# Routed rows sent to memory over two stages from two buffers, a fourth weight tile, and the last batch's routing drawn together

## The diff under test

- `hrow` and `slot` become two buffers each, used by batches in turn (`par`), and `sent` becomes two semaphores. In an ordinary stage four single sends stand at places 21, 23, 26 and 29, and the other four at places 1, 3, 7 and 11 of the next stage. Stages 5 and 7, in which the table of a part of the tiles is made, send all eight themselves: stage 5 in pairs at 21, 23, 25 and 27 with `pace` one output later than before (6, 7, 8 in place of 5, 6, 7), stage 7 singly at places 14 to 20 and one behind tile 50.
- POOL's spread_2 moves from place 30 to the front of place 29.
- Four `wtile` buffers; DVE copies weights three tiles ahead (AHEAD = 3).
- Tiles 0 to 28 stand at places 3 to 31 of stage 6, tiles 29 to 49 at places 0 to 20 of stage 7.
- In stage 7 the routing's functions stand at earlier places (`SOONER`) on all engines.
- `lexp` is written in `lshift`'s place, and `at_end` lies in a weight tile.

The diff, cut to its core (the repeated `hrow` and `slot` with an index are left out):

```diff
-XT, YT, WT = 6, 4, 3
+XT, YT, WT = 6, 4, 4
...
-        AHEAD = 2
+        AHEAD = 3
...
-        tiles_at = {B - 2: {3 + q: (q,) for q in range(26)}, B - 1: {2 + q: (26 + q,) for q in range(24)}}
+        tiles_at = {B - 2: {3 + q: (q,) for q in range(29)}, B - 1: {q: (29 + q,) for q in range(21)}}
...
+        SOONER = {5: 4, 6: 5, 7: 6, 8: 7, 11: 8, 12: 9, 13: 10, 15: 11, 16: 11, 18: 12, 19: 13, 20: 13, 21: 14,
+                  24: 15, 26: 16}
...
-                    pool.wait_ge(sent, SENDS * nxt)
+                    if not (isinstance(nxt, int) and nxt < 2):
+                        pool.wait_ge(sent[1 - it.par], SENDS * (it.turn + it.par))
...
+                at_once = isinstance(b, int) and b in (FIRST - 1, B - 1)
...
+                if not (isinstance(b, int) and (b < 1 or b == FIRST)):
+
+                    for q, n in ((1, 4), (3, 5), (7, 6), (11, 7)):
+                        if it.ffn and q > 1:
+                            work[q].append(lambda q=q: pace((q + 1) // 4))
+                        earlier_sends(q, n)
...
-                    for n in range(NT):
-                        if n:
-                            work[21 + 2 * n].append(lambda n=n: pace((5, 5, 6, 7)[n]))
-                        work[21 + 2 * n].append(lambda n=n: send_rows(n))
+                    if at_once and it.ffn:
+                        for n in range(NT):
+                            if n:
+                                work[21 + 2 * n].append(lambda n=n: pace(4 + n + (n > 0)))
+                            own_sends(21 + 2 * n, 2 * n, 2 * n + 1)
+                    elif at_once:
+                        for n in range(7):
+                            own_sends(14 + n, n)
+                    else:
+                        for n, q in enumerate((21, 23, 26, 29)):
+                            if n:
+                                work[q].append(lambda n=n: pace(5 + n))
+                            own_sends(q, n)
...
-                    work[30].append(spread_2)
+                    work[29].insert(0, spread_2)
...
             for j in rest_tiles:
                 send_tile(j)
+                if j == rest_tiles[0]:
+                    send_rows(B - 1, (B - 1) % 2, (7,))
```

More of the change, by code:

```diff
@@ L1075, in program_experts @@
         xh_f = sb("xh_f", [P, NT, D])
-        hrow = sb("hrow", [P, 2, NT, ROW])
+        hrow = [sb(f"hrow{i}", [P, 2, NT, ROW]) for i in range(2)]
         hT_f = sb("hT_f", [P, T])
@@ L1079, in program_experts @@
         lshift = sb("lshift", [P, NT, E])
-        lexp = sb("lexp", [P, NT, E])
+        lexp = lshift
         lsum = sb("lsum", [P, NT])
@@ L1099, in program_experts @@
         weighed = sb("weighed", [P, 2, NT, E])
-        slot = sb("slot", [P, 2, NT], I32)
+        slot = [sb(f"slot{i}", [P, 2, NT], I32) for i in range(2)]
         sh = sb("sh", [P, NT, D])
@@ L1277, in store @@
                              ).then_inc(stored[m % 2], 16)
-            sp.wait_ge(sent, SENDS * FIRST)
+            for i in range(2):
+                sp.wait_ge(sent[i], SENDS * FIRST // 2)
             sp.wait_ge(table_ready, 1)
@@ L1286, in _ @@
             gate_rows(gate_end[:], 5, 2, gate_end_in)
-            sp.wait_ge(sent, SENDS * B)
+            for i in range(2):
+                sp.wait_ge(sent[i], SENDS * B // 2)
             sp.wait_ge(table_ready, 2)
@@ L1351, in send_tile, with send_rows @@
                 ).then_inc(y_sent[j % YT], 16)
+            def send_rows(bb, par, some):
+                pool.wait_ge(slot_ready, bb + 1)
+                pool.wait_ge(row_ready, bb + 1)
+                settle(pool)
+                for n in some:
+                    k, t = n // NT, n % NT
+                    nc.gpsimd.indirect_dma_start(
+                        out=scratch["rows"].ap(),
+                        out_offset=bass.IndirectOffsetOnAxis(ap=slot[par][:, k, t:t + 1], axis=0),
+                        in_=hrow[par][:, k, t, :], in_offset=None).then_inc(sent[par], 16)
             def iteration(it):
@@ L1819, in find_slots @@
                     dve.wait_ge(slot_step, 3 * b + 3)
[L1820 removed]
+                    if not (isinstance(b, int) and b < 2):
+                        dve.wait_ge(sent[it.par], SENDS * it.turn)
                     with nc.allow_low_precision(reason="one whole number and seven zeros are added"):
[L1822 removed]
+                        nc.vector.tensor_reduce(slot[it.par][:], placed[:], AX.X, ALU.add).then_inc(slot_ready, 1)
                     nc.vector.tensor_reduce(newly[:], picked_b[:].rearrange("p t e -> p e t"), AX.X, ALU.add
```

56 lines of the change are left out of this document (27 added, 29 removed).

## What the kernel has to compute

```python
probs = jax.nn.softmax(flat @ gate_W, axis=-1)
topk_w, topk_idx = jax.lax.top_k(probs, TOP_K)          # TOP_K = 2
topk_w = topk_w / topk_w.sum(axis=-1, keepdims=True)
combine = (jax.nn.one_hot(topk_idx, n_exp) * topk_w[..., None]).sum(axis=1)
out = 0.5 * gelu(flat @ shared_W + shared_b)
for e in range(n_exp):
    h = gelu(flat @ W1[e] + b1[e])
    out = out + combine[:, e:e + 1] * (h @ W2[e] + b2[e])
out = layernorm(out) * gamma + beta
x = x + gb * out
```

## Baseline

| what | value |
|---|---|
| median of 3 runs | 1144.57 us (1140.25 to 1152.52) |
| the profiled execution | 1143.6 us |
| its span, first to last instruction | 1141.9 us |
| mean granted clock of PE, as a share of 2.4 GHz | 0.912 |
| busy in the span: PE, DVE, ACT, POOL | 942.1, 761.7, 588.6, 456.9 us |
| `program_experts` in the trace | from about 545 us on |
| stages 0 to 4 | about 640 to 847 us |
| first tile, last tile's products | 882.9 us, 1111 us |

### Profiler output for the unedited kernel

How to read it: one execution, slowest core, us unless ns; L and a number is a source line. 1 busy time by engine, 2 the same in 40 slices (tenths; PEclk the granted TensorE clock), 3 DMA queues, 4 the chain that set the end, 5 groups by cost and what they waited for, 6 DMA issues and landing times.

```text
span 1141.9 us, 23941 instructions
## 1 busy us (share of the span) xinstructions
PE 942.1 (83%) x7376; PEld 612.8 (54%) x7376; DVE 761.7 (67%) x1940; ACT 588.6 (52%) x1257; POOL 456.9 (40%) x632
## 2 busy tenths in 40 slices
PE   5489898989798989993199898999997987896982
PEld 3023333333233323332198798888886887896760
DVE  2578887879687878886188756655656554563552
ACT  1048676767576767781124524534542664664551
POOL 5230414131232222111324555565644437455673
PEclk9579999989899999996599899998998998998996
DMA  4432423232232323510700001000000112123332
GB/s 131 130 115 70 136 60 136 59 119 76 102 96 106 90 100 95 196 52 10 284 20 20 20 22 34 22 28 29 21 17 27 49 37 62 47 66 98 105 92 74
DMA packets 56333, 87.11 MB, mean 76 GB/s; under 512 B 10388, under 2 KB 41186, under 8 KB 55568
## 3 DMA queue, kind: packets, MB, share of 16 engines
q1 hardware_dynamic: 45392, 53.75, 16.3%
q0 software_dynamic: 10816, 31.84, 7.9%
HBM read 45.83 MB, written 40.24 MB: 75 GB/s over the span
## 4 chain that ended last, share of the span: by engine, by line
PE 34%; DVE 5%; issue 4%; ACT 3%; DMA 2%; POOL 2%; DVEq 0%; ACTq 0%; POOLq 0%; SPq 0%
PE a L2190 6%; PE a L2201 5%; PE tb L2014 5%; PE a L2006 5%; PE a L2024 4%; PE c L1980 2%; PE b_ L1980 2%; DMA xg<-tokens_dram,row_of 1%; PE b_ L2076 1%; ACT weights L1587 1%; PE b_ L1975 1%; ACT L1538 1%; PE tb L2182 1%; PE b_ L2068 1%; DMA back_dram<-weights,target 1%
## 5 line engine op out<-in xcount | busy, mean ns | idle before, releaser
L662 DVE TENSOR_REDUCE nmax<-ps_s 128x1 f32<-128x512 f32 x512 | 321.8, 683 | 65.7 <-PE ps_s L828 64.0
L556 ACT ACTIVATE p_ring<-ps_t 128x512 f32<-128x512 f32 x512 | 286.7, 598 | 130.8 <-PE ps_t L839 128.2
L828 PE MATMUL ps_s<-k_stack,q_stack 56*128 56x512 bf16 x512 | 183.4, 406 | 34.8 <-DMA q_stack<-q_parts_dram 15.9
L839 PE MATMUL ps_t<-q_stack,k_stack 59*128 59x512 bf16 x512 | 186.8, 394 | 6.0 <-issue 2.6
L852 PE MATMUL ps_av<-p_ring,v_ext 128*32 128x256 f32 x2048 | 167.7, 400 | 3.5 <-ACT att L566 2.3
L828 PEld LDWEIGHTS ps_s<-k_stack,q_stack 56*128 56x128 bf16 x512 | 39.9, 94 | 166.8 <-DVE nmax L662 91.1
L1347 POOL DMA_INDIRECT back_dram<-weights,target x78 | 87.2, 1118 | 89.5 <-DVE weights L1924 68.5
L1587 ACT ACTIVATE weights<-a,wtile 128x128 f32<-128x128 f32 x312 | 89.1, 371 | 60.7 <-PE a L2190 60.2
L2190 PE MATMUL a<-hTt,wtile 128*128 128x128 f32 x624 | 90.2, 291 | 18.3 <-issue 15.0
L1494 ACT ACTIVATE hid<-a 128x512 f32<-128x512 f32 x64 | 38.2, 597 | 113.0 <-PE a L2006 112.7
L2190 PEld LDWEIGHTS a<-hTt,wtile 128*128 128x128 f32 x624 | 82.8, 206 | 23.1 <-issue 18.5
(11 more groups left out here) (276 smaller groups left out, 1517.0 us busy)
## 6 DMA issues: line engine op xcount, KB each, us to landing
rows_dram<-wmod POOLq DMA_DIRECT2D x8, 2340.0 KB, 8.6
k_stack<-k_parts_dram SPq DMA_DIRECT2D x32, 192.0 KB
q_stack<-q_parts_dram SPq DMA_DIRECT2D x32, 192.0 KB
xt<-rows_dram SPq DMA_DIRECT2D x78, 65.0 KB, 1.8
wall<-in_wall SPq DMA_DIRECT2D x1, 4112.0 KB, 20.4
q_parts_dram<-q_parts SPq DMA_DIRECT2D x32, 128.0 KB, 2.4
weights<-back_dram SPq DMA_DIRECT2D x8, 512.0 KB, 4.5
k_parts_dram<-k_parts SPq DMA_DIRECT2D x24, 128.0 KB, 2.3
```

What stands on the lines that cost most here:

```text
L556: nc.scalar.activation(probs[:, u % RING, :], ps_t[u % TBANKS][:], ACT.Exp, scale=HD ** -0.5).then_inc(exp_done, 1)
L662: nc.vector.tensor_reduce(nmax[:, js, n:n + 1], ps_s[u % SBANKS][:], AX.X, ALU.max, negate=True).then_inc(max_done, 1)
L828: nc.tensor.matmul(ps_s[u % SBANKS][:], q_stack[par][row:row + STACK, c, quarter(t)], k_stack[par][row:row + STACK, c, :], start=True, sto ...
L839: nc.tensor.matmul(ps_t[u % TBANKS][:], k_stack[par][rows_, c, quarter(t)], q_stack[par][rows_, c, :], start=True, stop=True).then_inc(t_f ...
```

## Measured

Faster: a run takes 0.67% less time than it did.

The changed kernel takes 1135.79 us (median of 15 runs, 1133.26 to 1144.12); the kernel before, run beside it, 1142.69 (15 runs, 1138.85 to 1152.52). The ratio is 0.9933, with a 95% interval of 0.9909 to 0.9958: 6.9 us less. That is within 1%, as forecast, and 5.2 under the 1141.0. The span went from 1141.9 to 1133.7.

What follows compares the result with a forecast made beforehand. PE was taken as the bound almost everywhere, so only its waits and clock falls could yield gains. Terms -8.1 - 0.7 + 3.8 - 0.6 + 3.0 = -2.6 against 1143.6 gave 1141.0 us, range 1130 to 1151.

Steps and rivals of the forecast that it cites:

- Sends over two stages: Stages 1 to 4: incoming sends delay POOL's additions into the choice of experts; +3.0 us, from -9.4 to +10.6.
- the hold of the additions: Stages 1 to 4: POOL's additions block DVE's choice of experts by about 1.1 us per stage, +1.7 in all.
- The sign that I had set: Stages 1 to 4: PE's waits for q_exp near 2.5 us, with prob's neighbours held, would show the forecast right.
- The clock's part: Stages 1 to 4: PE's granted clock costs 1.3 us more.
- Rival 2: Stages 1 to 4: additions slide past the choice of experts, -9.4 us there; 1129 to 1132 us; chance 0.16.
- End of stage 6: Fewer sends before spread_2 and two covering tiles remove PE's whole 5.80 us wait; -8.1 us with clock and a shorter wait.
- rival 4: End of stage 6: norm_f still waits for rs_f, only -5 us is won; 1144.1 us; chance 0.06.
- Handover: From stage 5 to the first tile: later pace delays the last sends and first row load; +3.8 us, between 2.6 and 4.5.
- Four weight tiles: Stage 6, at 914.87: earlier copies end PE's weight-copy wait, but it then waits for DVE's product; -0.7 us, bounds 0 and -1.4.
- Tiles in every place and the closer routing: Batch 7's norm2_T to tile 55: POOL's two issues per tile keep the path long; -0.6 us, bounds -2.9 and +1.5.
- Rival 3: On the way to tile 55: weight copies stretch the sends, last send 4.3 us later; 1145.3 us; chance 0.06.

Runs made afterwards that it cites:

- The two early variants: Changed kernel with POOL's four additions moved from place 10 to place 4, in all stages or not in stage 6: 1129.5 and 1125.5 us.
- the kernel with eight sends: Changed kernel, but batch 6 sends all eight itself in stage 6, in pairs at places 21, 23, 25 and 27: 1139.8 us.
- the sends in pairs: Changed kernel, but stage 7 sends its eight in pairs at places 14 to 17, none behind tile 50: 1130.8 us.

## Review

### Why the prediction was right, and where it was not

*Sends over two stages: the term that was mis-sized.* +3.0 was forecast, -0.2 measured, and that is most of the 5 us by which 1141.0 was too high. The forecast was for stages 1 to 4: 1.7 of it for the additions, 1.3 for the clock. That DVE's slack takes up rs_b's lateness was right, as prob begins no later. The step that failed is the hold of the additions. They were said to cost 1.1 us a stage in their new place; against the variant that has them early, the way from prob to q_exp is 0.7 to 0.9 longer, 3.0 in the four stages instead of 4.4. Before, it was 2.8, so the additions' part is +0.2 and not +1.7. The sign that I had set, waits for q_exp near 2.5, did not come; they are 1.7 to 1.8 in these stages. The clock's part came out at 1.5, near the 1.3, but that was luck: stage 0, which was put at nothing, lost one fall of the clock and is 2.0 shorter, and with the sends in their own stage PE reaches the first tile after the same 256.9 us.

The sentence that put the rule of the Trainium skill ("SBUF — State Buffer", section "Who interferes with whom") beside the row made this term -1.0: whoever is first holds the shared port for one instruction. The changed trace agrees with it for each pair of instructions: products of 0.56 to 0.71 against 0.42 lost less than one addition (0.45), and the four additions were stretched by 0.24 to 0.57. But several products meet several additions in a stage, so the loss was 0.7 to 0.9 and not 0.42. The row that I went by, prob's 1.20, is from a stage where the additions had begun first, and it does not carry over to products that are already running.

*Rival 2: less than half of its price.* The additions did not slide past the choice of experts. The two early variants show what it is worth to have them out of it: stages 1 to 4 take 160.8 us in both, 4.3 less than before, where the rival gave 9.4. Its 2.7 of waiting are there (3.9 instead of 6.7 us of PE's waits for q_exp), but of its 6.7 for the clock only 1.6, as the clock still falls in two and three of the four stages. Stage 0, which the rival left out, gives another 3.5 to 5.1.

*End of stage 6: right.* All of the 5.80 went. The cover was as thin as said: rs_f was ready 4.0 after the start of DVE's product for tile 25 instead of 3.3, mostly because its power took 1.56 instead of 1.04, and norm_f stood 0.24. Undoing either half costs some 4 us, so that each of the two is needed; rival 4 (half of the wait stays) is what the kernel with eight sends does.

*Handover: the right cause, and a size helped by luck.* It is 3.2 instead of 3.8, and the pace makes it. But the sum let the first load move as far as the last send, 4.2. Counted from rs_f of stage 4 the send moved by 5.0 and the load by 3.3, as it followed the send sooner; no run shows why.

*Four weight tiles and everything behind tile 55: the second mis-sized term.* The forecast counted one place of stage 6 (-0.7) and nothing behind tile 55. Three tiles against four are worth 2.6 in the traces, of which 1.3 lies behind tile 55; the medians (1.7) do not tell it from the spread. The last stretch grew by 1.0, as the clock rose two pairs of products later behind the same wait of 10 us. With the sends in pairs it rises in the second pair as before, and the stretch is 31.0; no run shows what sets that time.

*Tiles in every place and the closer routing: right in size.* From norm2_T to tile 55 it is 58.3 us (forecast 59.6), and the wait at tile 55 stayed (6.48, forecast 5 to 8): POOL's two issues in each tile set the time of the last send, which the pairs showed. Rival 3 (sends stretched by copies) isn't needed for it.

### What to carry to other kernels

When a change moves work on an in-order queue, price what stands behind the moved work on the same queue first, but only as far as the chain behind it really starts later (rs_b came 1.1 late here, prob did not); here most of what was won and lost came from there (rs_f behind sends, tile outputs behind additions, the first tile's rows behind a wait for y). A small computation between two engines' chains is best put where its input has just come and the other engine is not yet in its critical chain, and that place can differ from stage to stage. And count a buffer's gain over all the loops that use it, not only at the wait where it was noticed.

### What was not expected of the hardware

DVE products and POOL additions that run at the same time slow each other. In stages 1 to 4 of the changed kernel a product was running when the additions began: 0.42 becomes 0.56 to 0.71, and four additions of 1.69 take 1.93 to 2.26. In stages 0, 1 and 3 of before prob (0.19 alone) was held to the end of the additions (1.92, 1.20, 0.86); it had begun 0.17 ahead of the first of them, and 0.55 and 0.88 behind it. In stages 2 and 4 it began 1.13 behind it and took 0.21 and 0.22, though the additions were still running. No run here tells what decides that.

A wait of PE costs more than its own length when the clock falls behind it: the 6.48 at tile 55 are followed by groups of 1.9 instead of 1.06, and with the wait ahead of tile 55 the stretch behind it is 2.9 us shorter.
